# Twelve of sixteen batches routed at the end of the slot stage, with one VectorE operation for a batch

### Which function is being tuned?

```python
def _dist2(x, y):
    nx = jnp.sum(x ** 2, axis=-1)[..., :, None]
    ny = jnp.sum(y ** 2, axis=-1)[..., None, :]
    return nx + ny - 2.0 * (x @ y.T)
...
xn = _rms_norm(x, scale)                      # x / sqrt(mean(x*x) + eps) * scale
ids = jnp.argmin(_dist2(xn, centroids), axis=-1)
for e in range(N_EXPERTS):
    h = jnp.einsum('bsd,dh->bsh', xn, up_w[e])
    a, g = jnp.split(h, 2, axis=-1)
    y = jnp.einsum('bsh,hd->bsd', a * jax.nn.silu(g), down_w[e])
    out = jnp.where((ids == e)[..., None], y, out)
return out + skip
```

### What was edited?

Each row's norm was `(x - mean) * root1`, then `* root2 * scale`, in two VectorE operations. It becomes `(x - mean) * scale` in one; the product of the two roots (`ratio`) is applied to the sum of squares (as the scale of the squaring) and to the row's products with the centroids. For groups 0 to 2 the norms, squares, turning and distances move into the last periods of the slot stage, where they write into buffers that the stage has done with and into the PSUM banks of `pq`; the chosen-expert arithmetic stays in the expert stage, once for twelve batches and once for four. GpSimd computes a finished group's roots earlier in its list. The core of the diff:

```diff
-ROUTING = {"scale": [P, D], "cT1": [P, DC, HP]}
+ROUTING = {"scale": [P, D], "cT1": [P, DC, HP], "nx": [S, B], "ratio": [S, B], "dots": [S, NG - 1, GB, E1]}
+ROUTING_SIGNALS = ("s_in", "lnd", "nrm", "nxd", "t_up", "dt_up", "bk_up")
...
-    ones = sb("ones3", [P, P])
+    ones = in_row[:, 0:P]
...
+    spent = [part[:].rearrange("p i c m -> p (i c m)") for part in cT]
+    xn = [cx[0][:S, b // KT, b % KT, 0:D] for b in range(B - GB)]
+    xnT = [spent[0][:, g * DC * GN:(g + 1) * DC * GN].rearrange("p (c m) -> p c m", c=DC) for g in range(NG - 1)]
+    sq = spent[0][:S, (NG - 1) * DC * GN:(NG - 1) * DC * GN + D]
+    dT = [spent[1][:, g * S:(g + 1) * S] for g in range(NG - 1)]
...
+    AHEAD = (("tx", 0, 0), ("tx", 1, 0), ("tx", 0, 1), ("tx", 1, 1))
+    BEHIND = (("dt", 0, 0), ("dt", 0, 1), ("tx", 0, 2), ("tx", 1, 2), ("bk", 0, 0), ("bk", 0, 1), ("dt", 0, 2), ("bk", 0, 2))
+    PQ = pieces(PQ_ORDER)
+    PQ = {piece: i for i, piece in enumerate((*PQ[:-2], *AHEAD, *PQ[-2:], *BEHIND))}
+    PG = {piece: i for i, piece in enumerate(pieces(PG_ORDER))}
...
+        def turn_rows(c, g):
+            out = begin_q("tx", c, g)
+            pe.wait_ge(nrm, GB * (g + 1))
+            for i in range(GB):
+                m = pe.transpose(out[:, i * S:(i + 1) * S], xn[GB * g + i][:, c * P:(c + 1) * P], ident[:S, :S])
+            m.then_inc(pq_pe, 1)
+
+        def distances(g):
+            out = begin_q("dt", 0, g)
+            if g == 0:
+                pe.wait_ge(s_in, 32)
+            pe.wait_ge(t_up, DC * (g + 1))
+            for c in range(DC):
+                for i in range(GB):
+                    m = pe.matmul(out[i * HP:(i + 1) * HP, 0:S], cT1[:, c, :], xnT[g][:, c, i * S:(i + 1) * S],
+                                  start=(c == 0), stop=(c == DC - 1))
+            m.then_inc(pq_pe, 1)
+
+        def turn_distances(g):
+            out = begin_q("bk", 0, g)
+            pe.wait_ge(dt_up, g + 1)
+            pe.transpose(out[:S, 0:P], dT[g], ident[:, :]).then_inc(pq_pe, 1)
+
+        def route(order):
+            for kind, c, g in order:
+                if kind == "tx":
+                    turn_rows(c, g)
+                elif kind == "dt":
+                    distances(g)
+                else:
+                    turn_distances(g)
...
             gate(n, "hn", 0)
+            if n == UNITS:
+                route(AHEAD)
             finish(n - 1, 0)
             turn_u(n, 2)
             turn_u(n, 3)
             finish(n - 1, 1)
+        route(BEHIND)
...
+        def row_squares(b):
+            act.wait_ge(nrm, b + 1)
+            act.wait_ge(lnd, 1 if b < 2 * GB else 2)
+            if b:
+                act.wait_ge(nxd, b)
+            act.activation(sq, xn[b], ACT.Square, scale=ratio[:, b:b + 1], accum_out=nx[:, b:b + 1]).then_inc(nxd, 1)
+
+        def rows_turned(c, g):
+            act.wait_ge(*pq_done("tx", c, g))
+            act.activation(xnT[g][:, c, :], pq_bank("tx", c, g)[:, 0:GN], ACT.Copy).then_inc(t_up, 1)
+
+        def distances_up(g):
+            act.wait_ge(*pq_done("dt", 0, g))
+            act.wait_ge(s_pe, GB * UNITS)
+            act.activation(dT[g], pq_bank("dt", 0, g)[:, 0:S], ACT.Copy).then_inc(dt_up, 1)
+
+        def distances_turned(g):
+            act.wait_ge(*pq_done("bk", 0, g))
+            act.activation(dots_up[:, g, :, :], pq_bank("bk", 0, g)[:S, 0:P].rearrange("s (b e) -> s b e", b=GB)[:, :, 0:E1],
+                           ACT.Copy).then_inc(bk_up, 1)
 
         for n in PERIODS:
             square(n, 0)
             forget(n - 2, 1)
+            if n == UNITS + 1:
+                for c, g in ((0, 0), (1, 0), (0, 1), (1, 1)):
+                    rows_turned(c, g)
+                distances_up(0)
+                distances_up(1)
+                for b in range(2 * GB, 3 * GB):
+                    row_squares(b)
+                rows_turned(0, 2)
+                rows_turned(1, 2)
+                distances_turned(0)
+                distances_turned(1)
+                distances_up(2)
+                distances_turned(2)
             square(n, 1)
             slots_up(n, 1)
             high(n, 0)
...
             reset(n - 1, 0)
             spread_up(n)
             reset(n - 1, 1)
+            if n == UNITS:
+                act.wait_ge(s_pe, GB * (UNITS - 1))
+                for b in range(GB):
+                    row_squares(b)
             candidate(n - 1, 0)
             exps(n, 0)
             exps(n, 1)
             forget(n - 1, 0)
             exps(n, 2)
             exps(n, 3)
+            if n == UNITS:
+                for b in range(GB, 2 * GB):
+                    row_squares(b)
             candidate(n - 1, 1)
             slots_up(n + 1, 0)
...
+        def ratios(at, groups):
+            dve.wait_ge(rt_up, LATE + 3 * groups)
+            dve.tensor_tensor(ratio[:, at], x_ext[:, at, D + 1], x_ext[:, at, D + 2], ALU.mult).then_inc(lnd, 1)
+
+        def norm(b):
+            dve.scalar_tensor_tensor(out=xn[b], in0=x_ext[:, b, 0:D], scalar=x_ext[:, b, D:D + 1], in1=scale[:S, :],
+                                     op0=ALU.subtract, op1=ALU.mult).then_inc(nrm, 1)
...
             finish(n - 2, 1)
+            if n == UNITS:
+                dve.wait_ge(s_in, 32)
+                dve.wait_ge(u_pe, GB * (UNITS - 1))
+                ratios(slice(0, 2 * GB), 2)
+                for b in range(GB):
+                    norm(b)
             slots(n + 1, 0)
             queries_up(n, 0)
             queries_up(n, 1)
             reset_n(n - 1, 0)
             slots(n + 1, 1)
             input_n(n - 1, 0)
+            if n == UNITS:
+                for b in range(GB, 2 * GB):
+                    norm(b)
             maxima(n, 0)
             shifts(n, 0)
             maxima(n, 1)
...
             recips(n, 2)
             input_n(n - 1, 1)
             state(n - 1, 0)
+            if n == UNITS:
+                ratios(slice(2 * GB, 3 * GB), 3)
+                for b in range(2 * GB, 3 * GB):
+                    norm(b)
...
             low(n + 1, 1)
+            final_roots(n - 1)
             change(n, 0)
             rms(n + 2)
-            final_roots(n - 2)
             change(n, 1)
...
-        for g in range(NG + 2):
-            if g < NG:
-                turn_group(g)
-            if 0 <= g - 1 < NG:
-                dots(g - 1)
-            if g == 1:
-                pe.wait_ge(made, 3)
-                pe.wait_ge(v, 1)
-                for c in range(DC):
-                    m = pe.matmul(pz[:S, 0:E1], onesf[:, :], csq[:, c, :], start=(c == 0), stop=(c == DC - 1))
-                m.then_inc(r_pe, 1)
-            if g >= 2:
-                turn_dots(g - 2)
+        turn_group()
+        pe.wait_ge(made, 3)
+        pe.wait_ge(v, 1)
+        for c in range(DC):
+            m = pe.matmul(pz[:S, 0:E1], onesf[:, :], csq[:, c, :], start=(c == 0), stop=(c == DC - 1))
+        m.then_inc(r_pe, 1)
+        dots()
+        turn_dots()
...
-        for g in range(NG + 1):
-            if g < NG:
-                for i in range(GB):
-                    squares(GB * g + i)
-                group_up(g)
-            if g:
-                dots_up(g - 1)
+        for b in range(B - GB, B):
+            squares(b)
+        group_up()
+        dots_copied()
...
         def norm(b):
-            g, i = b // GB, b % GB
-            dve.tensor_scalar(xl[:, b % 2, :], x_ext[:, b, 0:D], x_ext[:, b, D:D + 1], x_ext[:, b, D + 1:D + 2],
-                              ALU.subtract, ALU.mult).then_inc(lnd, 1)
-            dve.wait_ge(lnd, b + 1)
-            if g >= 2 and i == 0:
-                dve.wait_ge(t_pe, g - 1)
-                dve.wait_ge(nxd, GB * (g - 1))
-            dve.scalar_tensor_tensor(out=xn[:, g % 2, i, :], in0=xl[:, b % 2, :], scalar=x_ext[:, b, D + 2:D + 3], in1=scale[:S, :],
-                                     op0=ALU.mult, op1=ALU.mult).then_inc(nrm, 1)
-
-        dve.wait_ge(t["s_in"], 32)
-        for b in range(B):
+            dve.scalar_tensor_tensor(out=xn[:, b % GB, :], in0=x_ext[:, b, 0:D], scalar=x_ext[:, b, D:D + 1], in1=scale[:S, :],
+                                     op0=ALU.subtract, op1=ALU.mult).then_inc(nrm, 1)
+
+        def choose(at, dots):
+            n = at.stop - at.start
+            then(dve.tensor_tensor(dist[:, at, :], nx[:, at].unsqueeze(2).to_broadcast([S, n, E1]),
+                                   ny[:, :].unsqueeze(1).to_broadcast([S, n, E1]), ALU.add))
+            if at.stop == B:
+                dve.wait_ge(lnd, 3)
+                dve.wait_ge(backd, 1)
+            then(dve.tensor_tensor(cand[:, at, :], dots, ratio[:, at].unsqueeze(2).to_broadcast([S, n, E1]), ALU.mult))
+            then(dve.scalar_tensor_tensor(out=dist[:, at, :], in0=cand[:, at, :], scalar=2.0, in1=dist[:, at, :],
+                                          op0=ALU.mult, op1=ALU.subtract))
+            then(dve.tensor_reduce(best[:, 0, at], dist[:, at, :], AX.X, ALU.max))
```

(97 more changed lines are left out.)

### What did one profiled run look like?

One profiled execution on the slowest core, in us unless ns is written; L12 is line 12 of the kernel. 1 busy time (PEld: TensorE's weight loads), 2 busy tenths in 40 slices (PEclk: granted clock), 3 DMA queues, 4 the chain that ended last, 5 costly groups with the idle time before them and its releaser, 6 DMA issues. The chain is left out here.

```text
span 996.9 us, 22868 instructions
## 1 busy us (share of the span) xinstructions
PE 928.6 (93%) x7535; PEld 785.5 (79%) x7535; DVE 737.1 (74%) x2237; ACT 519.0 (52%) x1498; POOL 466.1 (47%) x641
## 2 busy tenths in 40 slices
PE   3999999999999999987999999999999996499997
PEld 3788888888888787986898899998899983266664
DVE  3789999999998675876677777887777767545552
ACT  1888888888888677754333444333444324011111
POOL 8677776777675477763122212122312221344432
PEclk9999999999999899997999999999999995599999
DMA  9301001000100112227100003400000007311110
GB/s 266 106 24 33 19 20 30 27 19 20 35 5 3 36 60 70 82 69 239 59 1 1 1 26 99 125 8 13 20 1 1 1 1 290 117 36 41 38 36 7
DMA packets 39541, 51.90 MB, mean 52 GB/s; under 512 B 6028, under 2 KB 35489, under 8 KB 39427
## 3 DMA queue, kind: packets, MB, share of 16 engines
q1 hardware_dynamic: 37410, 45.82, 14.8%
q0 software_dynamic: 2016, 4.64, 1.7%
HBM read 46.74 MB, written 4.62 MB: 52 GB/s over the span
## 5 line engine op out<-in xcount | busy, mean ns | idle before, releaser
L626 ACT ACTIVATE cx<-cT,nmax 112x375 f32<-112x375 f32 x256 | 153.3, 601 | 10.8 <-DVE nmax L822 8.5
L814 DVE CUSTOM_DVE_ANT_0 cT<-ps,maskf 112x375 f32<-112x375 f32 x256 | 128.1, 542 | 7.9 <-PE ps L341 7.2
L2071 POOL TENSOR_TENSOR tr<-hT,wihT 128x448 f32<-128x448 f32 x24 | 27.8, 1158 | 213.6 <-ACT wihT L1749 213.6
L354 PE MATMUL pt<-ident,cx 112*125 112x112 f32 x768 | 122.8, 283 | 3.3 <-DVE eT L830 1.7
L354 PEld LDWEIGHTS pt<-ident,cx 112*125 112x125 f32 x768 | 100.9, 188 | 26.4 <-issue 17.6
L1722 ACT ACTIVATE e<-pc,nb,kr 125x112 f32<-125x112 f32 x144 | 62.2, 442 | 52.5 <-DVE nb L1838 52.5
L2253 PE MATMUL e_ph<-e_up,e_xT 128*128 x168 | 80.8, 606 | 1.7 <-DVE e_xT L2475 1.7
L2351 ACT ACTIVATE e_th<-e_ph 128x512 f32<-128x512 f32 x21 | 12.6, 598 | 112.7 <-PE e_ph L2253 112.7
L940 DVE SCALAR_TENSOR_TENSOR x_ext<-ps,gates,x_ext 112x256 f32<-112x256 f32 x128 | 52.8, 477 | 24.6 <-PE ps L516 24.4
L1591 PEld LDWEIGHTS pc<-qT,cT 128*125 128x125 f32 x576 | 68.2, 189 | 3.3 <-ACT e L1722 1.2
L1602 PE MATMUL pu<-cx,e 125*112 125x257 f32 x288 | 70.4, 381 | 0.0
(11 more groups left out here) (354 smaller groups left out, 2744.4 us busy)
## 6 DMA issues: line engine op xcount, KB each, us to landing
e_up<-in_up_dram SPq DMA_DIRECT2D x8, 1024.0 KB, 14.2
ctxT<-in_ctxT_dram SPq DMA_DIRECT2D x16, 375.0 KB, 3.0
cx<-in_ctx_dram SPq DMA_DIRECT2D x48, 125.0 KB
cT<-in_ctxT_dram SPq DMA_DIRECT2D x16, 375.0 KB
rows<-in_ctx_dram SPq DMA_DIRECT2D x12, 375.0 KB
down<-in_down_dram SPq DMA_DIRECT2D x8, 512.0 KB, 7.2
down<-in_w_dram SPq DMA_DIRECT2D x2, 1024.0 KB, 11.6
x_rows<-x_ext SPq DMA_DIRECT2D x4, 455.0 KB, 3.4
```

Of the source, the lines that this page charges most:

```text
L354: m = pe.transpose(pt[:KP, j % 2, kt * S:(kt + 1) * S], ex[:, i % RING, kt * KP:(kt + 1) * KP], ident[:S, :S])
L626: act.activation(ex[:, i % RING, :], sm[:, i % RING, :], ACT.Exp, bias=nmax[par][:, i % H:i % H + 1], accum_out=esum[par][:, h:h + 1]).the ...
L814: dve.tensor_tensor_reduce(sm[:, i % RING, :], ps[:S, j, 0:KEYS], maskf[par][:], 1.0, -3.4028234e38, ALU.mult, ALU.max, mx[par][:, i % H:i ...
```

### How long did it take before?

| what | before |
|---|---|
| median of 3 runs | 997.77 us (997.07 to 1000.11) |
| the profiled execution's own time | 998.62 us |
| its span | 996.9 us |
| PE, PEld busy | 928.6 us (93%), 785.5 us (79%) |
| DVE, ACT, POOL busy | 737.1 us (74%), 519.0 us (52%), 466.1 us (47%) |
| instructions | 22868 |

### What was expected?

No single engine was the bound, but a chain from the last state update through routing to the first expert matmul. A gain of 10 us less 6 for the later opening gave about 4: 993.6 us, 990.0 to 997.8 in 8 of 10 cases.

### Faster or slower?

The kernel needs nearly the same time, 0.36% less.

The kernel after took 995.42 us (median of 13 runs, 993.27 to 996.84), the kernel before 999.81 us beside it (13 runs, 995.04 to 1000.39). The ratio is 0.9964, with a 95% interval of 0.9952 to 0.9976: about 3.6 us faster (the medians are 4.4 us apart). In a second series of runs the same change gave 0.9969 (0.9958 to 0.9980), about 3.1 us.

A forecast was written before the change was run, and what follows sets the result against it.

The forecast's parts named there:

- The routing at the opening takes 8 to 9 us instead of 20: Expert stage, opening to one-hot matmul: 8 to 9 us instead of 20.0, a gain of 11 to 12 us.
- The stage opens about 6 us later: End of slot stage: moved norms, squares and the chain through two PSUM banks delay the expert stage's opening about 6 us.
- The case on the other side: End of slot stage: the two-bank chain holds the barrier 13 us or more, kernel 1001 us; slower overall got 0.08.
- The load of `up` takes back more; the first expert matmul comes 24 to 25 us behind the opening instead of 34.8: Expert stage: gathers run while `up` still loads, so opening to first expert matmul gains 10 us.
- The norms at the opening take about 2 us instead of 14: VectorE at the expert stage's opening: four batches of one operation each remain of 16, about 2 us instead of 14.

### Why was the prediction right, and where a step was off?

The time fell by 3.6 us where about 4 were forecast, and the forecast's balance holds: a large gain at the opening of the expert stage (its first VectorE operation), most of it given back on either side. That the sum came so close has some luck in it: the delay ahead of the opening was 0.9 us smaller than forecast, and the gain behind it 0.7 us smaller. The time itself, 995.42 us against 993.6, is 1.8 us off: the kernel before took 999.81 us in the same series, 2.0 us more than the 997.77 us that the forecast started from.

- *The routing at the opening takes 8 to 9 us instead of 20.* It took 7.74 us from the opening to the one-hot matmul, a gain of 12.3 where 11 to 12 were forecast. The path was another than the one named, the last group's squares, turning and distances ahead of the choice: those were over in time, and the chain went through GpSimd's filling of constant tables, until 2.8 us behind the opening, and then through VectorE's 4.8 us of work on the choice of experts.
- *The stage opens about 6 us later.* It opened 5.1 us later. The parts were as argued: the last state update came 1.8 us later, behind the third group's norms on VectorE, and the chain of ScalarE and TensorE through two PSUM banks ended 3.6 us after GpSimd's last roots, so that the opening came 4.27 us behind GpSimd instead of 1.12. The case on the other side, in which that chain holds the opening back by 13 us or more, did not come about. A square was counted at 0.41 us and took 0.51 with its scale from `ratio`. With four squares of that chain put into an earlier idle time of ScalarE, the opening came 1.6 us sooner, which shows that the chain, not the roots, held the barrier.
- *The load of `up` takes back more; the first expert matmul comes 24 to 25 us behind the opening instead of 34.8.* It came 25.5 us behind. The load was to take back 1 to 2 us of the gain and took 2.9, so this term was sized too small. The first gather took 6.04 us instead of 3.11. With only half of the experts' first weights loaded it took 3.08 us and the kernel was about 7 us faster than before, while half of the load changed no measured time in the kernel before (0.9994, 0.9985 to 1.0004). The Trainium skill, page "DMA: Bandwidth & Descriptors", section "Queues, rings and completion order", says that each DMA engine takes turns between the queues that have work for it, packet by packet. The trace agrees in that the gather, on another queue than the load, took about twice its time; the runs do not tell taking turns from waiting for the load's end, since it landed as the load ran out.
- *The norms at the opening take about 2 us instead of 14.* The four that remain took 1.8 us. But the forecast priced the move and the single operation together, and the runs show that only one of them carries the gain. One operation for a batch, with all sixteen batches left in the expert stage, made the kernel 0.9957 of before (0.9940 to 0.9973): as much as the whole change within the intervals, with no later opening and the gather at 3.1 us. The move of twelve batches with two operations for each made it 1.0032 (1.0019 to 1.0045), slower, although the last four batches kept the single operation there.

So the main cause of the measured outcome is the single operation: alone it takes the way from the opening to the one-hot matmul from 20.00 to 16.78 us, until ScalarE's squares and copies bind. In that profile TensorE's granted clock was 0.96 and 0.89 over eight of these microseconds, against 0.50 before, so the part of the 3.2 us that is VectorE's saved time and the part that came with the clock stay open. On top of the single operation, moving twelve batches takes another 9.0 us out of that way (16.78 to 7.74) and costs 5.0 us ahead of the opening and 2.9 us in the gather, 1.1 us in net. With 0.8 us more behind the first matmul, which a second profile of the change shows as 0.2, the measured times do not tell the change from the single operation alone. With four of the moved squares put earlier on ScalarE the move did better, 0.9945 of before (0.9928 to 0.9961), but these intervals overlap too. The two parts are not independent: the second operation cost 3.2 us behind the opening when nothing was moved, and 5.7 us in the slot stage's tail, where VectorE's pieces stand directly ahead of the last state update.

### What carries over to other kernels?

Work moved out of a stage is not free because its new neighbours show idle engines: here it stood in the order of VectorE and ScalarE ahead of the pieces that end the stage, and 5 of 12 us came back there. Before moving, ask what the stage does next when it opens earlier or finishes sooner: a bulk load that had ended unseen now overlaps the first small transfer that everything waits for. And when a change makes an operation cheaper and also moves it, try the cheaper operation alone; here it gave the whole gain without the cost. And ask what else the new stage's start waits for: with the batches gone, it was the filling of constant tables that held VectorE there.

### What did the runs show of the hardware?

A VectorE norm took 0.47 us alone and up to 1.42 us while GpSimd ran a `TENSOR_TENSOR` of 448 columns on SBUF. Timeline of the kernel after: four norms beside a GpSimd operation of eight columns, then four of which the last runs beside the one of 448.

```profile
810.69 1.66 DVE L2065 SCALAR_TENSOR_TENSOR cx<-x_ext,z_scale 112x256 f32<-112x256 f32 x4
...
810.74 1.92 POOL L2188 TENSOR_TENSOR x_ext<-both,mhalf 112x8 f32<-112x8 f32 x1 [12.54 <-DVE both L2058]
...
813.53 2.61 DVE L2065 SCALAR_TENSOR_TENSOR cx<-x_ext,z_scale 112x256 f32<-112x256 f32 x4
...
814.71 1.15 POOL L2180 TENSOR_TENSOR tr<-hT,wihT 128x448 f32<-128x448 f32 x1 [1.74 <-ACT wihT L1796]
```

The delay came in two of the three groups of norms, 0.9 us each, and the second time it stood ahead of the last state update, half of that update's 1.8 us of delay. In the kernel with twelve batches moved and two operations for each, a `TENSOR_SCALAR` with one SBUF tile of 112x256 as its input took 1.34 us beside the GpSimd operation of 448 columns and 0.41 us alone. The Trainium skill, page "SBUF — State Buffer", section "Who interferes with whom", says that a VectorE instruction with two inputs in SBUF contends with a GpSimd instruction that reads SBUF, and the trace agrees for the operation of 448 columns: 1.42 us against 0.47. Beside the one of eight columns the norms kept 0.47 us, and GpSimd's operation took 1.92 us where it took 1.64 us at 827.11 beside no norm. No run here moved GpSimd's operation away, so this cause is read from the traces, not shown by an experiment.

A ScalarE square of 112x256 took 413 ns in the mean in the kernel before, and 497 to 507 ns in the kernels in which its scale is a value for each row, from a tile.

Four of ScalarE's squares that each wait for the one before followed one another at 0.71 us (826.39 to 828.52), those of the expert stage that wait for the one before last at 0.50 us (833.88 to 835.37).
